# Dealing GpSimd's attention work evenly, rows and transposes one step later, h_hi first, no GpSimd drain at the end

## What was changed

- Layernorm 1's statistics (VectorE): tiles 4 to 15 in steps 0 to 2, four tiles each, instead of one in each step 0 to 11. GpSimd's `rstd1` at steps 1, 3, 5 instead of 4, 8, 12.
- GpSimd: adding the bias to `xres` is done by step 6 (four tiles ahead of the loop, then 3, 2, 2, 2, 2, 1) instead of one a step to step 14; `shared_low` at steps 5 to 12 instead of 3 to 10; `sbh` at 8 instead of 6; `fill_unused` at 12 to 16 instead of 8 to 12; `residual` from step 10 instead of 9.
- ScalarE's `rows` one step later (7 instead of 6) and ahead of the copy of the transposed probabilities; the `x2T` transposes and copies at step 8 instead of 7; the last two tiles share a step; `shared_high` a step later.
- `h_hi` is computed before `g`, and TensorE's output products that need only `h_hi` come before those with `h_lo`, for shared chunks and routed tiles alike.
- The table `LOWS` is moved a little, and the block ends with no drain of GpSimd.

```diff
--- before.py
+++ after.py
@@ -53,7 +53,7 @@
...
-LOWS = {5: 1, 6: 2, 7: 2, 10: 1, 14: 1, 15: 2, 16: 2, 17: 1, 18: 1, 19: 2, 20: 2, 21: 2, 22: 2, 23: 2, 24: 2, 25: 1, 26: 2, 28: 2, 29: 2}
+LOWS = {5: 1, 6: 2, 7: 2, 9: 1, 10: 1, 14: 2, 15: 2, 16: 1, 17: 1, 18: 1, 19: 2, 20: 2, 21: 2, 22: 2, 23: 2, 24: 1, 25: 1, 26: 2, 28: 2, 29: 2}
...
@@ -188,7 +188,7 @@
...
-        block = es.enter_context(nc.Block())
+        block = es.enter_context(nc.Block(no_gpsimd_drain=True))
...
@@ -197,6 +197,14 @@
...
+        def rows_at(s):
+            return range(s - 7, NT) if s == NT + 5 else range(max(s - 7, 0), s - 6) if s < NT + 5 else ()
+        def x2T_at(s):
+            return range(s - 8, NT) if s == NT + 6 else range(max(s - 8, 0), s - 7) if s < NT + 6 else ()
...
@@ -360,6 +368,8 @@
...
+            bias_at = [0, 4, 7, 9, 11, 13, 15, NT]
             def fill_unused(k):
...
@@ -373,7 +383,8 @@
...
-            add_bias(0)
+            for t in range(bias_at[0], bias_at[1]):
+                add_bias(t)
...
@@ -394,9 +405,9 @@
...
-            for s in range(NT + 9):
-                if s % TPB == 0 and 0 < s < NT:
-                    rstd1(s // TPB)
+            for s in range(NT + 10):
+                if s in (1, 3, 5):
+                    rstd1(s // 2 + 1)
                 if s % 2 == 0 and 5 <= s - 1 < NT + 5:
...
@@ -406,24 +417,25 @@
...
-                if s + 1 < NT:
-                    add_bias(s + 1)
-                if s == 6:
+                if 1 <= s < len(bias_at) - 1:
+                    for t in range(bias_at[s], bias_at[s + 1]):
+                        add_bias(t)
+                if s == 8:
                     pool.wait_ge(ld_small, 16 * 4)
...
-                if 8 <= s < 13:
-                    fill_unused(s - 8)
-                if 3 <= s < 3 + NSH * PPE:
-                    shared_low(s - 3)
+                if 12 <= s < 17:
+                    fill_unused(s - 12)
+                if 5 <= s < 5 + NSH * PPE:
+                    shared_low(s - 5)
                 if 1 <= s <= NT:
...
-                if s >= 9:
-                    residual(s - 9)
+                if s >= 10:
+                    residual(s - 10)
                 if s == NT + 4:
...
@@ -532,10 +544,10 @@
...
-                if 7 <= s < NT + 7:
-                    t = s - 7
-                    act.wait_ge(x2t_psum, t + 1)
-                    A.activation(x2T_of(t), psA[:, 0:D].rearrange("p (c n) -> p c n", c=C), ACT.Copy).then_inc(x2t_sb, 1)
+                for t in x2T_at(s):
+                    act.wait_ge(x2t_psum, x2T_at(s)[-1] + 1)
+                    A.activation(x2T_of(t), psA[:, (t - x2T_at(s)[0]) * D:(t - x2T_at(s)[0] + 1) * D].rearrange("p (c n) -> p c n", c=C),
+                                 ACT.Copy).then_inc(x2t_sb, 1)
                 if 3 <= s < NT + 3:
...
@@ -547,18 +559,17 @@
...
+                for t in rows_at(s):
+                    act.wait_ge(rs2_done, t // 2 + 1)
+                    A.activation(row(t)[:, 0:D], xres[:, t], ACT.Identity, scale=rs2[:, t:t + 1], bias=nmr[:, t:t + 1]).then_inc(rows_done, 1)
                 if 2 <= s < NT + 2:
...
-                if 6 <= s < NT + 6:
-                    t = s - 6
-                    act.wait_ge(rs2_done, t // 2 + 1)
-                    A.activation(row(t)[:, 0:D], xres[:, t], ACT.Identity, scale=rs2[:, t:t + 1], bias=nmr[:, t:t + 1]).then_inc(rows_done, 1)
-                if 2 <= s < 2 + NSH * PPE:
-                    shared_high(s - 2)
+                if 3 <= s < 3 + NSH * PPE:
+                    shared_high(s - 3)
                 if s == NT - 2:
...
@@ -570,10 +581,10 @@
...
-                    A.activation(g[:, n % 2], h_bank[n % 2], ACT.Gelu, bias=bias).then_inc(g_done, 1)
                     if n >= 2:
...
+                    A.activation(g[:, n % 2], h_bank[n % 2], ACT.Gelu, bias=bias).then_inc(g_done, 1)
                     if n in (0, 7):
...
@@ -608,12 +619,12 @@
...
-                    A.activation(four(g[:, n % 2]), hb[:, n % 2], ACT.Gelu).then_inc(g3_done, 1)
                     if n >= 2:
...
+                    A.activation(four(g[:, n % 2]), hb[:, n % 2], ACT.Gelu).then_inc(g3_done, 1)
...
@@ -776,16 +787,17 @@
...
-                if s + TPB < NT:
-                    stats(s + TPB)
                 if s < NT:
...
-                if s + TPB < NT:
-                    aggregate(s + TPB)
+                if s < B - 1:
+                    for t in range(TPB * (s + 1), TPB * (s + 2)):
+                        stats(t)
+                    for t in range(TPB * (s + 1), TPB * (s + 2)):
+                        aggregate(t)
                 if 4 <= s < NT + 4:
...
@@ -842,7 +854,7 @@
...
-                        dve.wait_ge(h3hi_done, n - 1)
+                        dve.wait_ge(g3_done, n - 1)
                     V.tensor_tensor(out=hb[:, n % 2], in0=four(hT_bank[n % 2]),
...
@@ -946,7 +958,7 @@
...
-                pe.wait_ge(hlo_done, m + 1)
+                pe.wait_ge(hhi_done, m + 1)
                 if m == 0:
...
@@ -954,9 +966,11 @@
...
-                    for i, (a, b) in enumerate(((h_hi, s_lo), (h_lo, s_hi), (h_hi, s_hi))):
-                        last = T.matmul(y_bank[u], a[:, m % 2, u * P:(u + 1) * P], b[:, e, wc],
-                                        start=(m % CPG == 0 and i == 0), stop=(m % CPG == CPG - 1 and i == 2))
+                    for i, b in enumerate((s_lo, s_hi)):
+                        T.matmul(y_bank[u], h_hi[:, m % 2, u * P:(u + 1) * P], b[:, e, wc], start=(m % CPG == 0 and i == 0), stop=False)
+                pe.wait_ge(hlo_done, m + 1)
+                for u in range(TPG):
+                    last = T.matmul(y_bank[u], h_lo[:, m % 2, u * P:(u + 1) * P], s_hi[:, e, wc], start=False, stop=(m % CPG == CPG - 1))
                 last.then_inc(y_psum, 1)
...
@@ -975,12 +989,12 @@
...
-                if 7 <= s < NT + 7:
-                    t = s - 7
+                for t in x2T_at(s):
                     pe.wait_ge(rows_done, t + 1)
...
+                    first = (t - x2T_at(s)[0]) * D
                     for c in range(C):
-                        last = T.transpose(psA[:, c * P:(c + 1) * P], row(t)[:, c * P:(c + 1) * P], ident[:])
+                        last = T.transpose(psA[:, first + c * P:first + (c + 1) * P], row(t)[:, c * P:(c + 1) * P], ident[:])
                     last.then_inc(x2t_psum, 1)
...
@@ -998,8 +1012,8 @@
...
-                    if t >= 4:
-                        pe.wait_ge(x2t_sb, t - 3)
+                    if t >= 5:
+                        pe.wait_ge(x2t_sb, t - 4)
                     for c in range(C):
...
@@ -1036,7 +1050,7 @@
...
-                        pe.wait_ge(hhi_done, n - 1)
+                        pe.wait_ge(g_done, n - 1)
                     i = 0
...
@@ -1086,7 +1100,7 @@
...
-                        pe.wait_ge(hhi_done, CHUNKS - 1 + t)
+                        pe.wait_ge(g_done, CHUNKS - 1 + t)
                     k = 0
...
@@ -1107,18 +1121,21 @@
...
-                    pe.wait_ge(h3lo_done, n + 1)
+                    pe.wait_ge(h3hi_done, n + 1)
                     if n >= 2:
...
-                    k = 0
                     for c in range(HC):
-                        for a, b in ((h_hi, w_lo), (h_lo, w_hi), (h_hi, w_hi)):
-                            last = T.matmul(res_bank[n % 2], a[:, n % 2, c * P:(c + 1) * P],
-                                            b[:, bass.ds(e, 1), C * HF + c * D:C * HF + (c + 1) * D].squeeze(1),
-                                            start=(k == 0), stop=(k == 3 * HC - 1))
-                            k += 1
+                        for b in (w_lo, w_hi):
+                            T.matmul(res_bank[n % 2], h_hi[:, n % 2, c * P:(c + 1) * P],
+                                     b[:, bass.ds(e, 1), C * HF + c * D:C * HF + (c + 1) * D].squeeze(1),
+                                     start=(c == 0 and b is w_lo), stop=False)
+                    pe.wait_ge(h3lo_done, n + 1)
+                    for c in range(HC):
+                        last = T.matmul(res_bank[n % 2], h_lo[:, n % 2, c * P:(c + 1) * P],
+                                        w_hi[:, bass.ds(e, 1), C * HF + c * D:C * HF + (c + 1) * D].squeeze(1),
+                                        start=False, stop=(c == HC - 1))
                     last.then_inc(res_psum, 1)
...
```

## What the kernel has to compute

```python
x = x + xattn(ctx, ctx, layernorm(x))   # softmax(q k / 4) v, then @ Wo.T + bo
xn = layernorm(x)
h  = gelu(xn @ sw1 + sb1)               # 2 shared experts, 256 -> 512 -> 256
shared = (h @ sw2 + sb2.sum(0)) / 2
p, i = softmax(top2(xn @ router_w + router_b))
moe = sum over the 2 chosen of p * (gelu(xn @ w1[i] + b1[i]) @ w2[i] + b2[i])   # 8 experts
return x + shared + moe
```

## Where the time went without the edit

| | before |
|---|---|
| median of the timed runs | 366.49 us |
| the profiled execution: its own time, its span | 365.52 us, 363.7 us |
| granted TensorE clock over the span | 0.977 |
| TensorE busy | 323.2 us (89%) |
| VectorE busy | 227.9 us (63%) |
| ScalarE busy | 222.6 us (61%) |
| GpSimd busy | 190.2 us (52%) |
| GpSimd busy in slices 5 to 11 of 40 (36 to 100 us) | 0.8 to 0.9 and over |
| chain that ended last, by engine | PE 71%, POOL 10%, DVE 6%, ACT 6%, issue 3%, DMA 1% |

### Its profile

How to read it: one execution, slowest core, us unless ns; L and a number is a source line. 1 busy time by engine, 2 the same in 40 slices (tenths; PEclk the granted TensorE clock), 3 DMA queues, 4 the chain that set the end, 5 groups by cost and what they waited for, 6 DMA issues and landing times.

```text
span 363.7 us, 8139 instructions
## 1 busy us (share of the span) xinstructions
PE 323.2 (89%) x2306; PEld 272.7 (75%) x2306; DVE 227.9 (63%) x484; ACT 222.6 (61%) x407; POOL 190.2 (52%) x249
## 2 busy tenths in 40 slices
PE   4979987987689898998989989999999999999940
PEld 3756755665467787987979978989989889889930
DVE  0589998779724477686673555656665665666530
ACT  1256686666666767655666556666676766667620
POOL 4328899999732288774700003354535355335550
PEclk9998999999899999999999999999999999999995
DMA  7970000043000743257663313354453544534231
GB/s 255 406 283 3 3 1 16 29 138 123 2 2 1 243 179 133 88 179 232 211 197 102 132 59 47 60 89 80 71 86 63 88 80 68 89 62 74 31 43 14
DMA packets 22777, 36.92 MB, mean 102 GB/s; under 512 B 3248, under 2 KB 16944, under 8 KB 22352
## 3 DMA queue, kind: packets, MB, share of 16 engines
q1 hardware_dynamic: 14848, 25.06, 20.9%
q0 software_dynamic: 7456, 10.04, 16.1%
q10 hardware_dynamic: 432, 1.31, 1.1%
HBM read 23.21 MB, written 13.19 MB: 100 GB/s over the span
## 4 chain that ended last, share of the span: by engine, by line
PE 71%; POOL 10%; DVE 6%; ACT 6%; issue 3%; DMA 1%; ACTq 0%; DVEq 0%; POOLq 0%
PE psS L1093 15%; PE psP L1118 15%; PE psS L1044 10%; PE psS L958 6%; PE psP L958 6%; PE psS L1105 4%; POOL Pr L423 4%; PE psD L893 2%; PE psP L1019 2%; PE psD L994 2%; POOL s_lo L381 2%; PE psS L909 2%; PE psA L1006 1%; ACT PT L555 1%; ACT Pr L549 1%
## 5 line engine op out<-in xcount | busy, mean ns | idle before, releaser
L470 POOL DMA_INDIRECT out<-xres,xg x39 | 61.3, 1571 | 59.8 <-DVE xres L860 43.9
L1118 PE MATMUL psP<-w_lo,h_hi 128*128 x156 | 47.2, 303 | 3.3 <-DVE h_lo L868 3.3
L816 DVE TENSOR_TENSOR h_lo<-g,h_hi 128x512 fp32r<-128x512 f32 x32 | 22.6, 708 | 41.9 <-ACT h_hi L576 22.8
L846 DVE TENSOR_TENSOR sraw<-psS,b1T 128x512 f32<-128x512 f32 x39 | 27.0, 692 | 32.0 <-PE psS L1105 31.8
L1118 PE MATMUL psP<-w_hi,h_hi 128*128 x156 | 43.8, 281 | 0.0
L1118 PE MATMUL psP<-w_hi,h_lo 128*128 x156 | 43.7, 280 | 0.0
L573 ACT ACTIVATE g<-psS,sb1T 128x512 f32<-128x512 f32 x32 | 22.0, 689 | 31.6 <-PE psS L1044 31.5
L611 ACT ACTIVATE g<-sraw 128x512 f32<-128x512 f32 x39 | 24.6, 632 | 26.3 <-DVE sraw L846 26.3
L423 POOL TENSOR_TENSOR Pr<-Pr,inv 128x1024 f32<-128x1024 f32 x16 | 31.3, 1956 | 14.4 <-DVE inv L805 14.3
L603 ACT ACTIVATE sraw<-psS 128x512 f32<-128x512 f32 x39 | 23.3, 597 | 19.0 <-PE psS L1093 19.0
L1093 PE MATMUL psS<-w_lo,xt_hi 128*128 x78 | 34.3, 439 | 0.7 <-issue 0.7
(11 more groups left out here) (196 smaller groups left out, 925.9 us busy)
## 6 DMA issues: line engine op xcount, KB each, us to landing
wraw<-in_w SPq DMA_DIRECT2D x16, 512.0 KB, 5.6
xg<-xg_d SPq DMA_DIRECT2D x39, 130.0 KB, 2.1
sraw<-in_sw SPq DMA_DIRECT2D x2, 1024.0 KB, 11.7
out<-xres SPq DMA_DIRECT2D x4, 512.0 KB
xres<-in_x SPq DMA_DIRECT2D x3, 512.0 KB, 9.6
xTs<-in_xT SPq DMA_DIRECT2D x3, 512.0 KB, 10.3
xg_d<-filler SPq DMA_DIRECT2D x8, 130.0 KB, 2.2
s_free<-in_b SPq DMA_DIRECT2D x1, 1024.0 KB, 4.9
```

The lines of the kernel that those rows point to most:

```text
L470: pool.indirect_dma_start(out, bass.IndirectOffsetOnAxis(ap=xg[:, t % NXB, D:D + 1].bitcast(U32), axis=0), y[:, t % NYB], None, compute_op ...
L816: V.tensor_tensor(out=h_lo[:, n % 2], in0=g[:, n % 2], in1=h_hi[:, n % 2].bitcast(F32), op=ALU.subtract).then_inc(hlo_done, 1)
L846: V.tensor_tensor(out=hb[:, n % 2], in0=four(hT_bank[n % 2]), in1=b1T[:, bass.ds(e, 1), :].squeeze(1).unsqueeze(2).to_broadcast([P, HC, P] ...
L1118: last = T.matmul(res_bank[n % 2], a[:, n % 2, c * P:(c + 1) * P], b[:, bass.ds(e, 1), C * HF + c * D:C * HF + (c + 1) * D].squeeze(1), st ...
```

## Measured

Faster: a run takes 4.2% less time than it did.

The kernel after takes 350.7 us (median of 10 runs, 349.04 to 353.69) against 366.23 us of the kernel before (10 runs, 364.02 to 368.1): ratio 0.9578, 95% interval 0.9544 to 0.9612. That is 15.5 us less.

The account below looks back on a forecast made before the run. GpSimd was taken to set the attention's step and TensorE to saturate the shared and routed stages. 366.5 us less 3.5 (attention), 0.6 (h_hi first) and 2 (drain) gave about 360.4 us, range 355.5 to 365.5.

Parts of the forecast that it names:

- GpSimd's last instruction ends at 354.4 and the span at 363.7 ... my estimate is 2 us: End of the block: leaving out GpSimd's drain was put at 2 us, an estimate from the gap, since no row showed it.
- three unknown parts of 9.3 us: End of the kernel: last landing, drain and end of the block together fill 9.3 us after GpSimd's last instruction.
- TensorE is saturated, so h_hi first gives nothing there until the last tiles: Shared and routed stages: h_hi first gains only about 0.6 us, at the last tiles, where TensorE waited 1.28 us for h_lo.
- The attention, 3.5 us net: Attention: 6 us gained in the later steps, less some 2.5 us of delay by VectorE's early load, net 3.5 us.
- the delay by the early statistics: First attention steps: three more tiles in each of steps 0 to 2; step 0's hide in idle time, others delay 2.5 us.
- The seven steps from 5 to 12: Attention, multiply of step 5 to that of step 12: should take some 34.5 us instead of 40.06.
- TensorE's own 4.9 us a step: Attention while queries are made: TensorE's own work per step, from 17.25 us busy over 3.5 steps in 20 us.
- perhaps half a us: Last four attention steps, 18.4 us, held by the loop of rows, transposes, values and exponential: gain perhaps half a us.

## Looking back

### Why the prediction was wrong

The direction was right, the size was not: 6.1 us forecast, 15.5 measured. The main cause of the measured outcome is the drain of GpSimd with which the block of the kernel before ended: the kernel before with nothing changed but the drain left out took 358.95 us against 365.96, 7.0 of the 15.5 us. With the attention's part put back alone (statistics and biases early, `rows` and transposes later) the kernel after took 354.39 us instead of 350.7, and with g ahead of h_hi again 354.44: the attention and h_hi first bring about 3.7 us each. About 1 us is left for the table of lower parts.

- **"GpSimd's last instruction ends at 354.4 and the span at 363.7 ... my estimate is 2 us" for the drain: this step failed most.** Leaving out the drain alone took 7.0 us off the kernel before, and put back into the kernel after it cost 6.0 (356.71 us; 6.7 if each of the two is compared with the kernel before measured beside it). The trace before held the means for a better bound. A scatter-add (GpSimd's indirect DMA that adds a tile's result to `out`) took 3.8 us (median of the last five) from issue to landing. So the last one, which started at 352.84, had landed by about 356.7. The windows of the kernel before from there to the end of its span (length, busy us of TensorE's products and weight loads, VectorE, ScalarE, GpSimd; clock, DMA share, GB/s) show the last of the data before 357 us, and then no data movement and no engine's work:

```profile
356.00:357.00 1.00, 0.00 (x0) 0.00 (x0) 0.00 (x0) 0.00 (x0) 0.00 (x0) 0.50 0.14 20
357.00:363.70 6.70, 0.00 (x0) 0.00 (x0) 0.00 (x0) 0.00 (x0) 0.00 (x0) 0.50 0.00 0
```

  In the five traces without the drain the span ends 4.1 to 4.4 us after the last add starts, some 0.5 us after such a landing: nearly all the rest of the gap was the drain. The prediction took the landing, the drain and the rest of the end as three unknown parts of 9.3 us, and it could have subtracted the first. The Trainium skill ("Perfetto Trace Analysis", section "DMA Instruction — SWDGE (GPSIMD)") says that the profiler's end of such an instruction is the end of descriptor generation, not of the data's move; the trace agrees in that the data land later, with 1.56 us for the instruction against 3.8 from its issue to the landing.
- **"TensorE is saturated, so h_hi first gives nothing there until the last tiles": failed.** With g first again and all else kept, the kernel after took 354.44 us instead of 350.7, so h_hi first is worth 3.7 us where 0.6 was forecast. TensorE was not saturated at the seams: it waited 0.9 us for `h_lo` where the routed tiles begin, a wait that the trace before showed, and once in each of the last two tiles, 1.1 and 1.3 us, of which only the second was counted. The start of the routed tiles gained 1.0 us and the last tiles 1.4. The rest, about 1.2 us, came nearly all in the tiles between, without a wait for `h_lo` in the trace; its mechanism is open.
- **The table of lower parts was put at nothing, without a reason.** It says in which chunk of the shared experts VectorE splits how many pieces of the weights: chunks 16 and 24 now have one piece fewer each, chunks 9 and 14 one more. Two intervals between chunks, of 4.05 us each, became 3.44 to 3.61 in every kernel that has the new table; about 1 us, by elimination and not by a run of its own.
- **The attention, 3.5 us net: the sum came out, its terms did not, and that is in part luck.** With the old attention in the kernel after it took 354.39 us, 3.7 more. But the delay by the early statistics, forecast at 2.5 us, was 3.3 to 4.9 us at the multiply of step 5 in four traces, and 0.1 us in the trace with the statistics and biases late again. The seven steps from 5 to 12 took 35.5 us instead of 40.06, a gain of 4.5 us where 5.5 was forecast (34.5 us, from TensorE's own 4.9 us a step). Up to the multiply of step 12 the new attention thus lies between 0.4 us behind and 1.2 us ahead, not 3 ahead. The gain came behind it: from there to the first shared product 15.8 us instead of 18.8, where "perhaps half a us" was forecast. The 4.9 us a step rests on a misreading as well: the window of 60 to 80 us, whose 17.25 us of TensorE were shared out over 3.5 steps, held 3.7 (steps 8 to 12 took 21.7 us). And the steps in it took 21.1 us after the change, although GpSimd, busy for 19.62 of the 20 us before, was busy for 16.64: relief for GpSimd paid from step 5 to step 8 (18.4 us became 14.4) and hardly there.
- **A part of that cost and of that gain goes with TensorE's clock, which the prediction left out.** The windows of the kernel before, then of the kernel after, with the columns as above; the column ahead of the last two is the granted clock, 1.00 being 2.4 GHz and 0.50 being 1.2:

```profile
28.00:32.00 4.00, 4.00 (x36) 2.97 (x37) 3.96 (x8) 3.00 (x5) 3.83 (x3) 0.80 0.01 2
32.00:36.00 4.00, 4.00 (x36) 2.63 (x35) 3.33 (x7) 1.89 (x4) 3.81 (x5) 1.00 0.00 0
96.00:100.00 4.00, 3.10 (x25) 2.14 (x26) 2.15 (x5) 1.61 (x4) 3.91 (x5) 0.74 0.00 0
100.00:104.00 4.00, 4.00 (x47) 3.26 (x47) 0.43 (x2) 2.67 (x3) 3.48 (x4) 0.84 0.00 0
```

```profile
24.00:28.00 4.00, 0.51 (x5) 0.51 (x6) 3.93 (x7) 0.32 (x2) 2.46 (x2) 1.00 0.34 141
28.00:32.00 4.00, 3.44 (x30) 1.97 (x28) 3.93 (x12) 2.27 (x3) 1.95 (x3) 0.59 0.02 4
32.00:36.00 4.00, 3.19 (x13) 2.96 (x14) 3.86 (x5) 2.34 (x3) 3.92 (x6) 0.56 0.00 0
96.00:100.00 4.00, 3.82 (x41) 2.67 (x43) 2.04 (x4) 2.75 (x6) 3.82 (x8) 1.00 0.00 0
100.00:104.00 4.00, 3.21 (x59) 2.39 (x52) 1.75 (x3) 3.14 (x8) 3.26 (x3) 1.00 0.09 33
```

The early statistics hold VectorE (3.93 us of 4), TensorE works 0.51 us of 4, and then its clock is 0.59 and 0.56 over the next 8 us, where the kernel before had 0.80 and 1.00. In the kernel after with the drain back, whose attention is the same, it was 0.50 and 0.86; the multiply of step 3 started at the same time (35.33 and 35.35 us), that of step 4 at 40.04 us instead of 41.23. At 96 to 104 us it is the reverse. In the kernel before TensorE waited 1.91 us for `rows` there, and the next transposes, at a clock below full, took 1.97 us (timeline before):

```profile
96.90 0.44 PE L983 MATMUL psA<-ident,rows_b 128*128 128x128 f32 x2 [1.91 <-ACT rows_b L559]
97.17 1.19 PE L994 MATMUL psD<-WoT,OT 128*128 128x256 f32 x4
98.29 1.08 PE L1006 MATMUL psA<-PT,Vbd 128*32 128x128 f32 x16
99.31 1.97 PE L1019 MATMUL psP<-ident,Pr 128*128 128x128 f32 x8
```

The kernel after waits 0.99 us for them, keeps the full clock (1.00), and its transposes take 1.09 us (timeline after):

```profile
95.29 0.44 PE L997 MATMUL psA<-ident,rows_b 128*128 128x128 f32 x2 [0.99 <-ACT rows_b L564]
95.57 1.03 PE L1008 MATMUL psD<-WoT,OT 128*128 128x256 f32 x4
96.57 0.65 PE L1020 MATMUL psA<-PT,Vbd 128*32 128x128 f32 x16
97.39 1.09 PE L1033 MATMUL psP<-ident,Pr 128*128 128x128 f32 x8 [0.18 <-POOL Pr L435]
```

From the multiply of step 15 to the first shared product pass 5.1 to 5.5 us in the kernels with the old attention and 3.6 to 3.7 in those with `rows` a step later, the one with spread statistics among them: 1.5 to 1.8 us of the gain lies at this seam, which the prediction put at half a us at most.

### What to carry to other kernels

Read the end of a kernel as its own stage: take the last transfer's start and its issue-to-landing time, and ask of whatever lies behind the landing which option of the program's end may remove it; here 7.0 us of 364 lay there, and some 0.5 us stayed without the drain. This kernel can leave the drain out because GpSimd itself awaits the landing of its scatter-adds. An engine that is busy for 97% of a stage (139.5 us of the 144 of the routed tiles before) is not saturated at the stage's seams: list its longest waits one by one, since a change of order may pay there. Work that crowds one engine's in-order stream may be pulled forward even if it delays the first steps: with the early statistics, rstd and biases undone alone, the kernel after took 352.73 us instead of 350.7. And check a sum term by term, not only as a whole: here the attention's total was met while each of its terms was off.

### What the runs showed of the hardware that was not expected

- The drain of GpSimd at the end of a block that issued some 80 DMAs from GpSimd took 6.0 to 7.0 us; with 40 more small ones the end was 1.6 us longer (12.4 us instead of 10.8 from the start of the last scatter-add) in one execution.
- A stretch of 4 us in which TensorE worked 0.5 us was followed by 0.56 to 0.59 of the clock over the next 8 us in one trace; in the trace of the kernel with the drain back, with the same instructions in the attention, the clock was 0.50 in the first four of them and 0.86 in the next. The multiply of step 4 started at 41.23 us in the first and at 40.04 in the second, while that of step 3 started at 35.35 and 35.33. So the same instructions took 1.2 us more in one execution, where the clock was at full level later.
